# Attention: a cosine tile's key halves on two 64-row groups of the array, with eight plane products

## The edit

The cosine tile's two halves of keys are no longer multiplied by the same 128 rows. The rows of the queries' planes lie twice, in partitions 0 to 63 and 64 to 127; those of the keys lie in the same two groups, the first 512 keys in one and the last 512 in the other. Each group holds 64 rows: eight of the nine products of planes with 8 features each; the product of the two lowest planes is left out. One matmul uses one group. A head's planes come in twelve loads in place of six, and the unused rows that were cleared before are gone.

```diff
-        fk = [take(S // 2).bitcast(BF16) for _ in range(2)]
+        fk = [take(S // 4).bitcast(BF16) for _ in range(2)]
...
         share = take(S)
+        o += S // 2
...
         def load_f(sp, g, hh):
             gh = 2 * g + hh
-            for rep in range(3):
-                sp.dma_start(fq[hh][rep * 24:rep * 24 + 24, :],
-                             fq_planes[:, bass.ds(gh, 1), :, :].rearrange("l o d n -> l (o d) n")).then_inc(f_in[hh], 16)
-                sp.dma_start(fk[hh][rep * 24:rep * 24 + 24, :],
-                             fk_planes[rep, bass.ds(gh, 1), :, :].rearrange("o d n -> (o d) n").partition_broadcast(3)).then_inc(f_in[hh], 16)
+            for c in range(2):
+                for rep, n in enumerate((3, 3, 2)):
+                    at = 64 * c + rep * 24
+                    sp.dma_start(fq[hh][at:at + n * NQ, :],
+                                 fq_planes[0:n, bass.ds(gh, 1), :, :].rearrange("l o d n -> l (o d) n")).then_inc(f_in[hh], 16)
+                    sp.dma_start(fk[hh][at:at + n * NQ, :],
+                                 fk_planes[rep, bass.ds(gh, 1), :, c * 512:(c + 1) * 512].rearrange("o d n -> (o d) n").partition_broadcast(n)).then_inc(f_in[hh], 16)
...
-        F_IN, C_IN = 6 * 16, 8 * 16
+        F_IN, C_IN = 12 * 16, 8 * 16
...
-            sp.wait_ge(rows_cleared, 4)
             for hh in range(2):
                 load_f(sp, 0, hh)
...
-            for a in fq + fk:
-                pool.memset(a, 0.0).then_inc(rows_cleared, 1)
...
                         for c in range(2):
-                            last = pe.matmul(bank(2 * (u % 2) + c), fq[hh][:, st * P:(st + 1) * P],
-                                             fk[hh][:, c * 512:(c + 1) * 512], start=True, stop=True)
+                            last = pe.matmul(bank(2 * (u % 2) + c), fq[hh][64 * c:64 * c + 64, st * P:(st + 1) * P],
+                                             fk[hh][64 * c:64 * c + 64, :], start=True, stop=True)
                         last.then_inc(score_made, 1)
```

More of the change, by code:

```diff
@@ L372, in build_program @@
         stage = sem("stage")
-        rows_cleared = sem("rows_cleared")
         score_made = sem("score_made")
```

## The program it belongs to

```python
dots = jnp.einsum('bnsq,bntq->bnst', qq, kq)             # 8 features
fid = dots / jnp.maximum(qn[..., :, None] * kn[..., None, :], EPS_COS)
qw = fid * (1.0 + 0.1 * jnp.sin(fid * jnp.pi))
cw = jnp.einsum('bnsd,bntd->bnst', Q, K) / np.sqrt(HD)    # 32 wide
aw = RATIO * qw + (1.0 - RATIO) * cw
probs = jax.nn.softmax(aw, axis=-1)
heads = jnp.einsum('bnst,bntd->bnsd', probs, V)
```

## Baseline

| what | before |
|---|---|
| median of three runs | 2336.6 us (2334.74 to 2339.51) |
| profiled execution, its own time | 2342.93 us |
| its span | 2341.2 us |
| TensorE, VectorE, ScalarE busy | 80%, 63%, 47% |
| one sine stage (642 to 671 us): TensorE, VectorE, ScalarE busy | 24.62, 23.48, 23.50 of 29.00 us |
| granted TensorE clock in that stage | 0.94 |
| two tiles of a sine stage, start to start | 3.19 us |
| first cosine matmul of the program's attention | 183.86 us |

### One profiled run, no edit

How to read it: one execution, slowest core, us unless ns; L and a number is a source line. 1 busy time by engine, 2 the same in 40 slices (tenths; PEclk the granted TensorE clock), 3 DMA queues, 4 the chain that set the end, 5 groups by cost and what they waited for, 6 DMA issues and landing times.

```text
span 2341.2 us, 29696 instructions
## 1 busy us (share of the span) xinstructions
PE 1881.7 (80%) x8851; PEld 1092.2 (47%) x8851; DVE 1480.0 (63%) x2685; ACT 1089.6 (47%) x1532; POOL 314.2 (13%) x225
## 2 busy tenths in 40 slices
PE   7966889898888988989679999963888787528983
PEld 5642444444444444445445565432363635325552
DVE  4776788888888888887357677534566654411113
ACT  3546788888888888887211111112313131101113
POOL 0000000000000000000112112002322534322223
PEclk9986999999999999999689999976989888759997
DMA  4643221111111111110701110000010201032435
GB/s 125 171 135 115 80 64 56 57 56 56 59 56 58 57 56 57 56 56 14 216 18 34 30 45 15 30 27 0 18 37 18 73 8 61 6 109 73 108 93 160
DMA packets 183410, 150.04 MB, mean 64 GB/s; under 512 B 88185, under 2 KB 155121, under 8 KB 183350
## 3 DMA queue, kind: packets, MB, share of 16 engines
q1 hardware_dynamic: 174998, 140.67, 19.8%
q0 software_dynamic: 7680, 8.56, 1.9%
q10 hardware_dynamic: 672, 0.07, 0.0%
HBM read 94.95 MB, written 54.44 MB: 64 GB/s over the span
## 4 chain that ended last, share of the span: by engine, by line
PE 37%; issue 23%; DVE 17%; ACT 11%; POOL 5%; SPq 3%; DMA 1%; DVEq 1%; ACTq 0%; POOLq 0%
PE banks L1864 8%; DVE arena L1329 5%; PE banks L1808 5%; PE banks L2188 5%; PE banks L2047 4%; ACT arena L948 4%; PE banks L1822 3%; PE banks L2194 2%; ACT arena L926 2%; DVE arena L1391 2%; POOL x_by_expert L751 2%; PE banks L2123 1%; PE banks L1748 1%; SPq L426 1%; POOL arena L697 1%
## 5 line engine op out<-in xcount | busy, mean ns | idle before, releaser
L1329 DVE SCALAR_TENSOR_TENSOR arena<-arena,banks 128x1024 f32<-128x1024 f32 x256 | 309.6, 1217 | 108.1 <-ACT arena L948 98.6
L1345 DVE CUSTOM_DVE_ANT_0 arena<-arena,banks 128x1024 f32<-128x1024 f32 x256 | 307.5, 1216 | 52.6 <-PE banks L1864 52.6
L958 ACT ACTIVATE arena<-arena 128x1024 f32<-128x1024 f32 x256 | 293.5, 1147 | 52.8 <-DVE arena L1345 51.6
L948 ACT ACTIVATE arena<-banks 128x1024 f32<-128x1024 f32 x256 | 260.6, 1024 | 98.6 <-PE banks L1845 81.7
L1808 PE MATMUL banks<-arena 128*128 128x128 f32 x2048 | 275.4, 279 | 19.2 <-ACT arena L926 19.1
L1808 PEld LDWEIGHTS banks<-arena 128*128 128x128 f32 x2048 | 235.8, 143 | 104.8 <-issue 79.5
L1864 PE MATMUL banks<-arena 128*128 128x512 bf16 x1024 | 263.9, 384 | 17.4 <-DVE arena L1329 9.1
L2047 PE MATMUL banks<-arena 128*128 128x512 f32 x448 | 214.5, 641 | 30.6 <-DVE arena L1615 9.6
L1845 PE MATMUL banks<-arena 128*128 128x512 bf16 x512 | 163.1, 408 | 66.5 <-DVE arena L1329 48.7
L1296 DVE COPY arena<-banks 128x512 f32<-128x512 f32 x256 | 174.6, 682 | 8.5 <-PE banks L1808 8.5
L1980 PE MATMUL banks<-arena 128*128 128x512 f32 x384 | 172.3, 600 | 3.4 <-ACT arena L1018 3.4
(11 more groups left out here) (227 smaller groups left out, 2666.6 us busy)
## 6 DMA issues: line engine op xcount, KB each, us to landing
arena<-in_L_attn_x SPq DMA_DIRECT2D x16, 512.0 KB, 5.2
arena<-q_planes SPq DMA_DIRECT2D x64, 128.0 KB
arena<-k_planes SPq DMA_DIRECT2D x64, 128.0 KB
q_planes<-arena SPq DMA_DIRECT2D x16, 384.0 KB, 2.9
k_planes<-arena SPq DMA_DIRECT2D x16, 384.0 KB, 4.1
arena<-q_planes SPq DMA_DIRECT2D x32, 192.0 KB
arena<-k_planes SPq DMA_DIRECT2D x32, 192.0 KB
arena<-fq_planes SPq DMA_DIRECT2D x96, 48.0 KB
```

What stands on the lines that cost most here:

```text
L948: act.activation(sn[u % 2], bank(2 * (u % 2), 2), ACT.Sin, scale=SIN_SCALE).then_inc(sin_made, 1)
L958: act.activation(logits[:, u, :], logits[:, u, :], ACT.Exp, scale=-1.0, bias=nmax[:, u:u + 1], accum_out=rsum[:, u:u + 1]).then_inc(exp_ma ...
L1329: dve.scalar_tensor_tensor(out=logits[:, u, :], in0=sn[u % 2], scalar=10.0, in1=bank(2 * (u % 2), 2), op0=ALU.add, op1=ALU.mult).then_inc( ...
L1345: dve.tensor_tensor_reduce(out=logits[:, u, :], in0=logits[:, u, :], in1=bank(2 * (u % 2), 2), scale=1.0, scalar=3.0e38, op0=ALU.add, op1= ...
```

## A guess before measuring

Rings of waits, with no engine full, were taken to bound the sine stage. A 14 us gain from overlapped cosine halves, less 3 us at the start, gave net -11 us: 2325 us, range 2309 to 2341.

## Timing with the edit

Change in run time: +0.41%.

The changed kernel takes 2346.72 us (median of 8 runs, 2344.09 to 2352.91) against 2338.71 us before (8 runs beside them): a ratio of 1.0041, 95% interval 1.0028 to 1.0053. It is slower by 8.0 us, where a gain of 11 us was forecast. The profiled execution took 2349.33 us, its span is 2347.6 us.

What follows compares the result with a forecast made beforehand.

Steps and rivals of the forecast that it cites:

- The rings of waits in the sine stage: Sine stage: no engine is full; two equally long rings of waits set a 3.19 us round, each containing the cosine pair once.
- a full VectorE: Sine stage: a shorter cosine pair shortens the round only until VectorE is full; it idles 0.24 us a round.
- What the change of the array's form takes back: Sine stage, between transposes and cosines: second group's weights and the array's changing form take 0.1 us off the saving.
- the 0.21 us of overlap: Cosine pair: two halves side by side in two row groups and banks could take 0.38 us, not 0.59.
- The gain of the steady pairs: Sine stages: about 0.11 us saved a round, x 8 rounds x 16 pairs, 14 us in all.
- The lower clock as the way to a slower end: Sine stage: less matmul time might lower the 0.94 granted clock; 0.2 us more a round would be 26 us. Slower: 0.14.
- The start, put at 3 us: Attention's start: first pair waits for twelve loads, not six, 5 us, less at most 2 without the clearing: 3 us.
- Later loads are issued a stage ahead and stay hidden: Plane loads after the start: issued a stage ahead, they stay hidden; no cost was set for them.

## Afterwards

### Why the prediction was wrong

The main cause: the change doubles the number of plane loads in SyncE's queue, from six to twelve a head, and that queue, which issues in order, has no room at the attention's start, where it also holds the first score planes and 27 us of weights for the stages behind the attention. The third pair begins 23.6 us later than before. The old matmuls with each load cut in two, at the same bytes, lose 24.8 us (2360.45 us against 2335.67). The changed kernel with half of its plane loads issued from GpSimd's queue gains 17.0 us (2318.63 against the same 2335.67).

- The rings of waits in the sine stage: right. The prediction held that the cosine pair stands in each ring of TensorE, ScalarE and VectorE and that a shorter pair shortens the round of two tiles. The pair fell from 0.59 to 0.39 us and the round from 3.19 to 3.09. The prediction's limit, a full VectorE, is nearly reached: VectorE was busy for 14.97 of 16 us of such rounds before (653 to 669 us) and for 15.68 after (722.2 to 738.2), so a still shorter cosine pair has little left to win there.
- What the change of the array's form takes back: right. 0.1 us was set against the 0.21 us of overlap. From the first transpose to the cosine matmul it was 0.90 us before and 0.99 after. The trace names VectorE as the releaser there, but the idle time of the weight load is 0.17 us behind the full-array transposes in all five rounds from 722 to 735 us, also in the one where it waited for nothing ("0.17 <-issue" at 722.16); before, none is listed. So it goes with the change of form and not with VectorE. Behind the short full-array matmuls of L1832 none is listed either (726.65), so it is not one price for every change. The Trainium skill (TensorEngine Tiling (Array Packing), Tiling Modes) says that a change of mode drains the engine; the 0.17 us agree with a small price of that kind.
- The gain of the steady pairs: right. 0.11 us x 8 rounds, 0.9 us a pair, was forecast; a pair from the fifth to the sixteenth takes 55.69 us after 56.76, which is 1.07 us.
- The lower clock as the way to a slower end: did not come. The granted clock is 0.93 in a sine stage after (716 to 742 us) and was 0.94, in both near the level of 2.4 GHz, though TensorE was busy for 20.4 of 26 us in place of 24.6 of 29.
- The start, put at 3 us: only the wait for the first head's planes was counted. The first sine stage begins 1.3 us later, so that wait grew by even less. But the queue was still behind when the second pair's planes were due: its sine stage began 9.8 us later.
- "Later loads are issued a stage ahead and stay hidden": this is the step that failed. The prediction put the cost of all later loads at nothing, with no row of the queue behind the first loads beside it. It holds for the steady pairs: TensorE lists no wait for a load from 335 to 1110 us, the rest of the attention. At the start the queue goes from load to load with no pause above about 0.5 us, so the twelve more loads of the first, the second and the third pair add up, 36 at about 0.75 us. The second pair's values are issued at 311.86 us after 286.02, and TensorE waits 6.9 us for them, and 15.1 us in four waits for score planes; before, it waited for neither.

The account closes: 23.6 us lost by the third pair; 14.7 us won back by the sixteenth, which begins 8.9 us late; 8.0 us in the medians. With the weights' loads moved to the last pair, where the queue has little to do, the changed kernel takes 2323.32 us and the kernel before 2331.44: most of the loss is gone. The third pair is still 6.3 us later in the one than in the other (303.27 against 297.02); that is what the twelve loads cost without the weights ahead of them.

The Trainium skill (DMA: Bandwidth & Descriptors, Issuing engines are not separate DMA queues) says that starting DMAs from several engines saves only the issuing engine's time, which is usually small beside the DMA. The first half agrees with the kernel whose loads went out in two queues. The second holds here for one load: the last one that the first cosine matmul needs takes 0.73 us of the queue from 180.04 us in the kernel before, and that matmul starts at 183.86. But the issues of one queue add up, and 36 of them made the loss.

### What to carry to other kernels

When a change splits loads, count the entries and their issue time in the queue that carries them, and follow that queue over the stage in which it has no idle time, to the first entry that somebody waits for, not only to the first load. A steady stage that hides its loads says nothing of the start, where the queue also carries loads that are not needed until much later. If the finer loads are needed, weights that are due much later should stand behind them, or part of the loads should go into another idle engine's queue.

### What the runs showed of the hardware that was not expected

Cutting a load in two did not shorten its issue. In the timeline a load of 24 rows of 1024 bf16 took 0.73 us of SyncE's queue before (243.08), and one of 24 rows of 512, in the kernel with the loads cut in two, the same:

```profile
249.47 0.73 SPq L416 DMA_DIRECT2D arena<-fk_planes  x1
```

Loads of 16 rows took 0.66 (253.97 in the changed kernel). So these small loads cost their entry in the queue, nearly whatever they carry. That is no price for every load: the same four loads of the score's queries, of the first pair's two heads, took 2.47 and 6.13 us in the kernel before. Why is not shown.

```profile
185.50 2.47 SPq L426 DMA_DIRECT2D arena<-q_planes  x4
...
193.93 6.13 SPq L426 DMA_DIRECT2D arena<-q_planes  x4
```

Two matmuls on two row groups of 64 lie over each other fully: 0.39 us for both, 0.38 for one on the whole array. The change from the full-array transposes to them cost 0.17 us of idle weight load, and 0.09 us of the time to the next matmul.
